# Constant products on TensorE ahead of the second to fourth turn and of the second product of the first stack

## The chip, the cores and the metric

The kernel runs on one core of a Trainium2 chip. The metric is the device time of one execution in microseconds. The kernel before takes 237.28 us, the median of two runs (237.25 and 237.31).

## The reference

One decoder layer on x of 4 sequences x 256 tokens x 256 features: three residual blocks, each behind a layer norm. The change lies in the first, a stack of eight quantised linear layers:

```python
def _quant_weight(w):
    scale = jnp.mean(jnp.abs(w)) + EPS
    return jnp.clip(jnp.round(w / scale), -1.0, 1.0) * scale
def _quant_act(x):
    s = 127.0 / (jnp.max(jnp.abs(x), axis=-1, keepdims=True) + EPS)
    return jnp.clip(jnp.round(x * s), -128.0, 127.0) / s
def layer(h, w):
    return jnp.einsum('bsh,oh->bso', _quant_act(h), _quant_weight(w)), None
y, _ = jax.lax.scan(layer, x, W)          # W: 8 x 256 x 256
...
x = x + _L0_attn_ref(_layernorm(x), W)
x = x + _L0_xattn_ref(_layernorm(x), ctx, seg, ...)   # 16 heads, latent queries and keys, rotary part
x = x + _L0_ffn_ref(_layernorm(x), w1, w2, w3)        # ternary weights, sigmoid gate
```

Each layer of the stack needs the largest absolute value of every row of the layer ahead of it, so its steps follow one another and can't be merged.

## The kernel before, in words

The 1024 tokens are eight tiles of 128 rows, taken in four groups of two tiles. The stack is run in two halves: half 0 has groups 0 and 1, half 1 has groups 2 and 3. A half has 16 steps s; step s works on layer `s // 2` for group `s % 2` of the half, so while one group is on VectorE and ScalarE the other is on TensorE. For one step the work passes through four engines:

- VectorE takes the peaks of the product in PSUM (`peaks`, line 761), and makes from them the rounding factor (`factors`, lines 771 and 779);
- ScalarE multiplies and rounds the rows into `above_magic` (`round_rows`, line 397);
- TensorE turns four 128x128 blocks of them into a PSUM bank (`turn_stack`, line 1199; line 1193 in the layer that works on two float16 halves);
- VectorE copies the turned rows to `rows_T` (`copy_turned`, line 785; ScalarE's lines 410 and 419 in the other cases);
- TensorE multiplies them with the layer's ternary weights (`multiply`, line 1214).

Each engine has its program written out by hand, in order. Between the steps of half 0, TensorE does work for the keys and values of the attention block: `key_step` (lines 1228, 1237, 1249, 1257, each split in two parts 0 and 1), whose results ScalarE copies out (`key_copy`, lines 361, 365, 369), and the totals of the weights' absolute values, a matmul with a tile of ones (`weight_totals`, line 1170). VectorE waits for the latter to set the thresholds of two layers (`thresholds`, lines 698 to 701), and only then goes on to the next peaks: in its program `thresholds(1)` stands between `factors(0, 2)` and `peaks(0, 3)`.

At the start TensorE also does work that nobody reads: 14 float16 products of 512 columns (line 1402), and `keep_awake(times)`, which multiplies the 128x128 float32 tile `ones` with itself into bank 7 so many times (line 1175). It is called twice, six times over ahead of `turn_stack(0, 0)` and twice over ahead of `multiply(0, 0)`. It waits for nothing, and nothing waits for its semaphore `array_awake`. A float32 product stands in the trace as two passes, each with its own weight load, so `keep_awake(6)` is 12 rows of the trace.

TensorE's program around the change is then:

```python
            turn_stack(0, 0)
            keep_awake(2)
            multiply(0, 0)
            ...
            for s in range(1, 6):
                turn_stack(0, s)
                key_step(s - 1, 0)
                multiply(0, s)
                key_step(s - 1, 1)
                if s == 1:
                    weight_totals(1)
```

In `...` stands the product for the rotary keys (line 1416). `turn_stack(0, 1)` writes bank 3, `turn_stack(0, 2)` bank 2, `turn_stack(0, 3)` bank 3 again. `weight_totals(1)` writes two columns of bank 5, which is otherwise free at that time.

Of the kernel before, what the change touches and what calls it, by code (L numbers as in the profile page):

```python
# [16 lines left out]
P = 128  # L17
# [27 lines left out]
def build(nc, x, w_attn, ident16, ident32, ctxT, seg, w_kvc, w_dq, w_ukqT, w_qr, w_uvT, w_kr, w_o, w12, w3, rope_q, rope_k,  # L45
          key_index, neg_eye, out):
    with ExitStack() as ctx:
        def sb(name, shape, dt):
            return ctx.enter_context(nc.sbuf_tensor(name, shape, dt))
# [47 lines left out]
        ones = sb("ones", [P, P], F32)  # L97
# [59 lines left out]
        def bank(n):  # L157
            return banks[n][:, :]

        def tile_product(i):  # L160
            return bank(i // G % 2)[:, D * (i % G):D * (i % G) + D]
# [4 lines left out]
        def turned_rows(g):  # L166
            return turn_bank(g).bitcast(F16).rearrange("p (j c) -> p j c", j=G)
# [993 lines left out]
        def _(pe):  # L1161
            def weight_totals(n):

                t = TOTALS[n]
                pe.wait_ge(stack_sums_ready, t.stop)
                if n == 2:
                    pe.wait_ge(key_step_copied, FIRST_KEYS + 2)
                elif n == 3:
                    pe.wait_ge(stack_thresholds_ready, 3)
                nc.tensor.matmul(bank(TOTALS_BANK[n])[:, t], ones[:], stack_sums[:, t], start=True, stop=True).then_inc(stack_totals_ready, 1)  # L1170

            def keep_awake(times):

                for _ in range(times):
                    last = nc.tensor.matmul(bank(7)[:, 0:P], ones[:], ones[:], start=True, stop=True)
                last.then_inc(array_awake, 1)

            def turn_stack(h, s):

                q, g = s // 2, 2 * h + s % 2  # L1180
                if g == 2:
                    pe.wait_ge(turned_copied[3] if q > 0 else turned_copied[0], q if q > 0 else L)
                elif g == 3:
                    pe.wait_ge(turned_copied[2], q + 1)
                elif q > 0:
                    pe.wait_ge(turned_copied[g], q)
                if q == HALVED:
                    pe.wait_ge(low_ready[g], 1)
                    for j in range(G):
                        for n, half_of in enumerate((row_low, row_high)):  # L1190
                            for k in range(KD):
                                c = (k * 2 + n) * P
                                last = nc.tensor.transpose(turned_rows(g)[:, j, c:c + P], half_of[:, G * g + j, k * P:(k + 1) * P], id16[:])
                    last.then_inc(turned[g], 1)
                    return
                pe.wait_ge(rounded[g], q + 1)
                for j in range(G):
                    for k in range(KD):
                        last = nc.tensor.transpose(turned_rows(g)[:, j, k * P:(k + 1) * P],  # L1199
                                                   above_halves[:, G * g + j, k * P:(k + 1) * P, 0], id16[:])  # L1200
                last.then_inc(turned[g], 1)

            def multiply(h, s):

                q, g = s // 2, 2 * h + s % 2
                pe.wait_ge(turned_copied[g], q + 1)
                if h == 0:
                    pe.wait_ge(stack_ternary_ready, q + 1)
                elif q == 0:
                    pe.wait_ge(stack_added, g - 1)  # L1210
                parts = 2 if q == HALVED else 1
                for i in range(G * g, G * g + G):
                    for n in range(parts * KD):
                        last = nc.tensor.matmul(tile_product(i), rows_T[:, i, n * P:(n + 1) * P], stack_w[:, q, n // parts, :], start=n == 0,  # L1214
                                                stop=n == parts * KD - 1)
                last.then_inc(products_ready[g], 1)
# [184 lines left out]
            for k in range(WAKE):  # L1401
                last = nc.tensor.matmul(bank(3), wake[:, 0:P], wake[:], start=True, stop=True)
            last.then_inc(array_awake, 1)
            pe.wait_ge(keyside_in, 64)
            for k in range(KD):
                last = nc.tensor.matmul(bank(6)[:, 0:B * LK], wkvc[:, k, :], ctx_T[:, k, :], start=k == 0, stop=k == KD - 1)
            last.then_inc(latent_kv_done, 1)
            weight_totals(0)
            keep_awake(6)
            pe.wait_ge(id_in, 16)  # L1410
# [3 lines that stand above are left out]
            pe.wait_ge(latent_kv_copied, 1)  # L1414
            for m in range(2):
                last = nc.tensor.matmul(bank(7)[:, B * LK * m:B * LK * (m + 1)], wkr[:, m, :], kvc[0:KVC, :], start=True, stop=True)
            last.then_inc(latent_kv_done, 1)
            for s in range(1, 6):
                turn_stack(0, s)
                key_step(s - 1, 0)  # L1420
                multiply(0, s)
                key_step(s - 1, 1)
                if s == 1:
                    weight_totals(1)
# [211 lines left out]
```

## Time and profile before

| | |
|---|---|
| median of two runs | 237.28 us |
| the profiled execution | 237.64 us |
| its span, first to last instruction | 235.8 us |
| TensorE matmuls busy | 209.1 us, 89% |
| VectorE busy | 176.8 us, 75% |
| ScalarE busy | 115.4 us, 49% |
| GpSimd busy | 36.9 us, 16% |
| mean granted clock of TensorE | 0.986 of full |

The span leaves 1.84 us of the profiled execution's time outside it. PE is TensorE's matmuls, PEld its weight loads, which run beside them; DVE is VectorE, ACT is ScalarE, POOL is GpSimd. Ends of matmuls are modelled, so successive matmuls overlap in the rows: their spacing is read from their starts, or from the weight loads. The granted clock is a share of 2.4 GHz, so 0.50 is 1.2 GHz.

### The profile page before, as it was taken

How to read it: one execution, taken by the hardware profiler on the slowest of the kernel's cores; microseconds unless marked ns; L12 is line 12 of the kernel's file. 1: busy time of each engine (PE TensorE's matmuls, PEld its weight loads, DVE VectorE, ACT ScalarE, POOL GpSimd, SP SyncE). 2: the span in 40 equal slices, each digit the busy share in tenths (PEclk: the TensorE clock that was granted, in tenths of full speed). 3: DMA queues.
4: the chain of work that ended last, by engine and by line, in shares of the span. 5: the costliest groups of instructions: out<-in, count | busy, mean ns of one | idle time of the engine just before them, and what ended most of it. 6: DMA issues, size and time to landing. Idle time of an engine off the chain costs nothing.

```text
span 235.8 us, 4161 instructions
## 1 busy us (share of the span) xinstructions
PE 209.1 (89%) x1568; PEld 145.9 (62%) x1568; DVE 176.8 (75%) x445; ACT 115.4 (49%) x228; POOL 36.9 (16%) x82
## 2 busy tenths in 40 slices
PE   7678965897999998997999889999899979789994
PEld 2554443454777685874877767978587847335562
DVE  1877875798999269698486889999988786675542
ACT  2468757265676468162473631033433535864330
POOL 2015504132001100322012030002303030000000
PEclk9799979999999999999999999999999999999999
DMA  6999700062000000000000000000000000000022
GB/s 212 397 329 421 203 0 0 3 250 118 1 3 0 3 0 0 3 0 0 3 1 3 0 1 3 0 3 0 0 4 0 0 3 0 0 0 3 1 88 89
DMA packets 5987, 12.64 MB, mean 54 GB/s; under 512 B 880, under 2 KB 3696, under 8 KB 5456
## 3 DMA queue, kind: packets, MB, share of 16 engines
q1 hardware_dynamic: 5312, 11.77, 14.0%
q10 hardware_dynamic: 656, 0.62, 0.8%
q8 instruction: 12, 0.20, 0.3%
q14 instruction: 7, 0.06, 0.1%
HBM read 11.34 MB, written 1.05 MB: 53 GB/s over the span
## 4 chain that ended last, share of the span: by engine, by line
PE 45%; DVE 28%; ACT 10%; issue 10%; DMA 3%; POOL 1%; POOLq 1%; ACTq 1%; DVEq 0%
PE bank L1324 8%; PE bank L1378 6%; PE bank L1396 5%; PE bank L1353 5%; PE bank L1214 4%; ACT above_magic L397 3%; PE bank L1308 3%; DVE arena_u L864 3%; DMA cos_sin_k<-rope_k 3%; DVE arena_o L840 3%; DVE peak L761 3%; PE bank L1294 2%; PE bank L1199 2%; DVE ssum L871 2%; DVE arena_a L840 2%
## 5 line engine op out<-in xcount | busy, mean ns | idle before, releaser
L397 ACT ACTIVATE above_magic<-bank,round_factor 128x256 f32<-128x256 f32 x56 | 23.5, 471 | 22.9 <-DVE round_factor L779 22.6
L1353 PE MATMUL bank<-absorbed_values,arena_u 128*128 128x256 f32 x128 | 29.7, 381 | 0.0
L761 DVE TENSOR_REDUCE peak<-bank 128x2 f32<-128x512 f32 x28 | 19.2, 685 | 11.7 <-PE bank L1214 11.5
L1214 PE MATMUL bank<-stack_w,rows_T 128*128 128x256 f16 x144 | 22.0, 282 | 4.6 <-DVE rows_T L785 2.3
L1353 PEld LDWEIGHTS bank<-absorbed_values,arena_u 128*128 128x128 f32 x128 | 23.5, 190 | 3.0 <-ACT arena_u L441 0.2
L663 POOL TENSOR_TENSOR arena_u<-arena_u,srec 128x1024 f32<-128x1024 f32 x8 | 15.2, 1903 | 60.8 <-DVE srec L872 60.8
L1378 PE MATMUL bank<-rows_T,stack_w 128*128 128x512 f16 (+1 forms) x96 | 22.1, 380 | 0.2 <-ACT rows_T L452 0.2
L637 POOL TENSOR_TENSOR floor_product<-peak_floor,round_factor 128x2 f32<-128x2 f32 x28 | 8.7, 309 | 81.4 <-DVE round_factor L779 72.2
L1214 PEld LDWEIGHTS bank<-stack_w,rows_T 128*128 128x128 f16 x144 | 12.6, 100 | 13.5 <-DVE rows_T L785 6.1
L441 ACT COPY arena_u<-bank 128x512 f32<-128x512 f32 x16 | 9.4, 585 | 17.7 <-PE bank L1343 17.7
L1294 PE MATMUL bank<-latent_qT,wqr 96*128 96x256 f32 x64 | 17.2, 391 | 0.7 <-ACT latent_qT L431 0.7
L1257 PE MATMUL bank<-arena_u 128*128 128x256 f32 x64 | 17.6, 393 | 0.0
L1324 PE MATMUL bank<-key_turns,arena_o 64*128 64x64 f32 x256 | 15.3, 273 | 0.8 <-DVE arena_o L840 0.8
L1378 PEld LDWEIGHTS bank<-rows_T,stack_w 128*128 128x128 f16 (+1 forms) x96 | 9.1, 100 | 10.9 <-issue 0.9
L1324 PEld LDWEIGHTS bank<-key_turns,arena_o 64*128 64x128 f32 x256 | 14.8, 188 | 1.6 <-DVE arena_o L840 1.1
L1308 PE MATMUL bank<-absorbed_keys,latent_qT 96*128 96x512 f32 x32 | 15.2, 597 | 0.6 <-DVE arena_u L864 0.6
L1324 PE MATMUL bank<-key_turns,arena_a 64*128 64x64 f32 x256 | 15.4, 273 | 0.0
L1324 PEld LDWEIGHTS bank<-key_turns,arena_a 64*128 64x128 f32 x256 | 14.9, 188 | 0.7 <-issue 0.4
L436 ACT ACTIVATE arena_u<-arena_u 128x1024 f32<-128x1024 f32 x8 | 8.4, 1056 | 11.8 <-DVE arena_u L864 11.8
L1199 PE MATMUL bank<-id,above_magic 128*128 128x128 f16 x112 | 10.9, 219 | 3.5 <-ACT above_magic L397 3.3
L1199 PEld LDWEIGHTS bank<-id,above_magic 128*128 128x128 f16 x112 | 7.3, 99 | 9.3 <-issue 7.2
L1294 PEld LDWEIGHTS bank<-latent_qT,wqr 96*128 96x128 f32 x64 | 11.1, 189 | 2.9 <-ACT latent_qT L431 1.3
(131 smaller groups left out, 385.1 us busy)
## 6 DMA issues: line engine op xcount, KB each, us to landing
arena_a<-w_attn SPq DMA_DIRECT2D x8, 256.0 KB, 7.9
arena_o<-w_o SPq DMA_DIRECT2D x2, 1024.0 KB, 13.7
arena_k<-w SPq DMA_DIRECT2D x1, 1408.0 KB, 5.8
arena_k<-w_ukqT SPq DMA_DIRECT2D x1, 1280.0 KB, 8.8
xs<-x SPq DMA_DIRECT2D x4, 256.0 KB, 7.6
out<-xs SPq DMA_DIRECT2D x8, 128.0 KB, 1.8
arena_k<-w SPq DMA_DIRECT2D x1, 640.0 KB, 6.8
row_high<-seg SPq DMA_DIRECT2D x1, 512.0 KB, 9.3
```

What stands on the lines that cost most here:

```text
L397: last = nc.scalar.activation(above_magic[:, i, :], src, ACT.Identity, scale=round_factor[:, i:i + 1], bias=MAGIC)
L663: nc.gpsimd.tensor_tensor(probs[i % 2], probs[i % 2], srec[:, i % 2, :].unsqueeze(2).to_broadcast([P, H, LK]), ALU.mult).then_inc(probs_do ...
L761: nc.vector.tensor_reduce(peak[:, t], src, axis=AX.X, op=ALU.max, apply_absolute_value=True).then_inc(peaked[g], 1)
L1199: last = nc.tensor.transpose(turned_rows(g)[:, j, k * P:(k + 1) * P], above_halves[:, G * g + j, k * P:(k + 1) * P, 0], id16[:])
L1214: last = nc.tensor.matmul(tile_product(i), rows_T[:, i, n * P:(n + 1) * P], stack_w[:, q, n // parts, :], start=n == 0, stop=n == parts * ...
L1257: last = nc.tensor.matmul(key_bank(n)[:, D * m:D * (m + 1)], latent_blocks[:, b, :], value_factors[:, 2 * j + m, :], start=True, stop=True)
L1294: last = nc.tensor.matmul(rotary_bank(k)[:, S * e:S * (e + 1)], wqr[:, 2 * R * m:2 * R * (m + 1)], latent_qT[:, S * b:S * (b + 1)], start= ...
L1308: nc.tensor.matmul(bank(3 + m), latent_qT[:, tok], absorbed_keys[:, b, 8 * m:8 * m + 8, :].rearrange("q h k -> q (h k)"), start=True, stop ...
L1324: last = nc.tensor.matmul(bank(3 + m)[:, LK * r:LK * (r + 1)], rotary_q[b % 2][half(m), n, r, pos], key_turns[half(m), b, n, :], start=Fal ...
L1353: last = nc.tensor.matmul(bank(7)[:, 0:D], probs_T[i % 2][:, P * m:P * (m + 1)], absorbed_values[:, i // 2, m, :], start=m == 0, stop=m == ...
L1378: last = nc.tensor.matmul(gate_bank(n, m)[0:rows(j)], ff_w12_ternary[:, k // 2, F * m + P * j:F * m + P * j + rows(j)], ff_rows_T[:, k % 2 ...
L1396: last = nc.tensor.matmul(result(i), hidden_parts[c][r, n, j, t], ff_w3_ternary[r, j, :], start=j == 0 and n == 0, stop=j == FJ - 1 and n ...
```

## The change

`keep_awake` is given a second argument, the bank that it writes, and is called four times more, in the loop over steps 1 to 5: seven products into bank 5 ahead of `turn_stack(0, 1)`, two into bank 5 ahead of `multiply(0, 1)`, two into bank 2 ahead of `turn_stack(0, 2)` and two into bank 2 ahead of `turn_stack(0, 3)`. That is 13 products more, 26 passes of 128 columns.

```diff
-            def keep_awake(times):
+            def keep_awake(times, b=7):
 
                 for _ in range(times):
-                    last = nc.tensor.matmul(bank(7)[:, 0:P], ones[:], ones[:], start=True, stop=True)
+                    last = nc.tensor.matmul(bank(b)[:, 0:P], ones[:], ones[:], start=True, stop=True)
                 last.then_inc(array_awake, 1)
...
             for s in range(1, 6):
+                if s < 4:
+                    keep_awake((7, 2, 2)[s - 1], (5, 2, 2)[s - 1])
                 turn_stack(0, s)
                 key_step(s - 1, 0)
+                if s == 1:
+                    keep_awake(2, 5)
                 multiply(0, s)
                 key_step(s - 1, 1)
                 if s == 1:
```

TensorE's order before, from the product for the rotary keys (L1416) to the turn of step 3; L1199 is a turn, L1228 half a key step, L1214 a product of the stack, L1170 the totals:

```order
L1416 MATMUL bank7<-kvc,wkr 128x256 x2
L1199 MATMUL bank3<-id16,above_magic 128x128 x4
L1228 MATMUL bank6<-arena_k 64x96 x4
L1214 MATMUL bank1<-stack_w,rows_T 128x256 x4
L1228 MATMUL bank6<-arena_k 64x96 x4
L1170 MATMUL bank5<-stack_sums,ones 128x2
L1199 MATMUL bank2<-id16,above_magic 128x128 x4
L1228 MATMUL bank7<-arena_k 64x96 x4
L1214 MATMUL bank0<-stack_w,rows_T 128x256 x4
L1228 MATMUL bank7<-arena_k 64x96 x4
L1199 MATMUL bank3<-id16,above_magic 128x128 x4
```

The same stretch of TensorE's order with the change; L1175 is `keep_awake`:

```order
L1416 MATMUL bank7<-kvc,wkr 128x256 x2
L1175 MATMUL bank5<-ones 128x128 x7
L1199 MATMUL bank3<-id16,above_magic 128x128 x4
L1228 MATMUL bank6<-arena_k 64x96 x4
L1175 MATMUL bank5<-ones 128x128 x2
L1214 MATMUL bank1<-stack_w,rows_T 128x256 x4
L1228 MATMUL bank6<-arena_k 64x96 x4
L1170 MATMUL bank5<-stack_sums,ones 128x2
L1175 MATMUL bank2<-ones 128x128 x2
L1199 MATMUL bank2<-id16,above_magic 128x128 x4
L1228 MATMUL bank7<-arena_k 64x96 x4
...
```

Nothing is moved past anything else; four pieces are put in. The last of them follows directly:

```order
L1214 MATMUL bank0<-stack_w,rows_T 128x256 x4
L1228 MATMUL bank7<-arena_k 64x96 x4
L1175 MATMUL bank2<-ones 128x128 x2
L1199 MATMUL bank3<-id16,above_magic 128x128 x4
```

It stands between the second half of key step 1 and the turn of step 3. The programs of the other engines and of the queues are the same.

## Rows read from the trace of the kernel before

**Rows 1.** The page's heads: span, busy times, granted clock in 40 slices.

```profile
span 235.8 us, 4161 instructions
PE 209.1 (89%) x1568; PEld 145.9 (62%) x1568; DVE 176.8 (75%) x445; ACT 115.4 (49%) x228; POOL 36.9 (16%) x82
PEclk9799979999999999999999999999999999999999
```

**Rows 2.** Stretches: bounds and length in us, busy times, clock, DMA share, GB/s.

```profile
8.90:12.10 3.20, 3.20 (x14) 2.92 (x13) 2.91 (x11) 1.46 (x5) 0.45 (x2) 0.50 0.98 411
15.30:22.50 7.20, 4.91 (x58) 3.24 (x58) 5.52 (x18) 6.26 (x14) 3.31 (x8) 1.00 1.06 414
29.20:32.60 3.40, 1.37 (x16) 0.69 (x12) 3.16 (x13) 2.01 (x6) 0.19 (x1) 1.00 0.00 0
32.80:36.00 3.20, 3.20 (x20) 2.27 (x20) 2.03 (x6) 1.94 (x5) 0.10 (x1) 0.50 0.00 0
38.30:40.90 2.60, 0.04 (x1) 0.00 (x0) 1.04 (x4) 1.80 (x5) 1.23 (x3) 1.00 0.00 0
60.00:150.00 90.00, 85.07 (x685) 65.18 (x684) 70.94 (x174) 45.77 (x90) 13.47 (x34) 1.00 0.01 1
```

**Rows 3.** TensorE's weight loads: L1175's (ns min/median/max), then in time from 12.8 us.

```profile
L1175 PEld LDWEIGHTS bank<-ones x16: 190/332/333, 10.3 to 13.2; 128*128 128x128 f32 x16
...
12.82 0.53 PEld L1175 LDWEIGHTS bank<-ones 128*128 128x128 f32 x4
14.10 0.73 PEld L1416 LDWEIGHTS bank<-kvc,wkr 64*128 64x128 f32 x4 [0.21 <-issue]
16.26 0.23 PEld L1199 LDWEIGHTS bank<-id,above_magic 128*128 128x128 f16 x4 [1.43 <-ACT above_magic L397]
```

**Rows 4.** TensorE's matmuls in time, 10 to 23 us.

```profile
10.32 2.50 PE L1175 MATMUL bank<-ones 128*128 128x128 f32 x12
...
16.26 0.40 PE L1199 MATMUL bank<-id,above_magic 128*128 128x128 f16 x4 [1.03 <-ACT above_magic L397]
16.87 0.55 PE L1228 MATMUL bank<-arena_k 128*64 128x96 f32 x8 [0.21 <-ACT absorbed_values L389]
17.35 0.61 PE L1214 MATMUL bank<-stack_w,rows_T 128*128 128x256 f16 x4
17.89 0.55 PE L1228 MATMUL bank<-arena_k 128*64 128x96 f32 x8
18.37 0.38 PE L1170 MATMUL bank<-stack_sums,ones 128*128 128x2 f32 x2
18.62 0.38 PE L1199 MATMUL bank<-id,above_magic 128*128 128x128 f16 x4
18.93 0.55 PE L1228 MATMUL bank<-arena_k 128*64 128x96 f32 x8
20.40 0.61 PE L1214 MATMUL bank<-stack_w,rows_T 128*128 128x256 f16 x4 [0.92 <-DVE rows_T L785]
21.63 0.38 PE L1199 MATMUL bank<-id,above_magic 128*128 128x128 f16 x4
```

**Rows 5.** VectorE, 16 to 23 us, and the weight load ahead of the turn of step 3.

```profile
16.70 0.42 DVE L785 TENSOR_SCALAR rows_T<-bank 128x512 f16<-128x512 f16 x1 [0.45 <-PE bank L1199]
18.80 0.16 DVE L698 TENSOR_SCALAR stack_scales<-bank 128x2 f32<-128x2 f32 x1 [0.73 <-PE bank L1170]
19.93 0.42 DVE L785 TENSOR_SCALAR rows_T<-bank 128x512 f16<-128x512 f16 x1
21.60 0.24 PEld L1199 LDWEIGHTS bank<-id,above_magic 128*128 128x128 f16 x4 [0.29 <-issue]
22.05 0.42 DVE L785 TENSOR_SCALAR rows_T<-bank 128x512 f16<-128x512 f16 x1 [0.31 <-PE bank L1199]
```

**Rows 6.** TensorE's matmuls in time, 31 to 38 us.

```profile
31.46 0.27 PE L1193 MATMUL bank<-id,row_low 128*128 128x128 f16 x2 [1.50 <-DVE row_low L801]
...
32.74 1.89 PE L1214 MATMUL bank<-stack_w,rows_T 128*128 128x256 f16 x8 [0.68 <-ACT rows_T L410]
35.41 1.01 PE L1237 MATMUL bank<-kvc,arena_u 64*96 64x256 f32 x4
36.35 1.05 PE L1214 MATMUL bank<-stack_w,rows_T 128*128 128x256 f16 x8
```

## The prediction

> **What bounds the kernel now.** I read the page's heads first, for the span, the engines' shares and the granted clock in slices; then the clock by stretches; then TensorE's and VectorE's rows in order of time from 10 to 23 us, where the change puts its work; last the same rows from 29 to 38 us.
>
> TensorE is busy 209.1 of 235.8 us [rows 1], so over the whole kernel it is the fullest engine. In the stretch that the change touches it isn't: from 15.3 to 22.5 us it is busy 4.91 of 7.20 us, VectorE 5.52, ScalarE 6.26 [rows 2]. There no engine is full; one step hands to the next (peaks, factor, rounding, turn, copy, product), and what counts is how late each hand-over is. The reader is to see in [rows 4] which TensorE rows follow the one before at once and which carry an idle time with a releaser. The first half of key step 0 at 16.87 waited for ScalarE; from there the product of step 1 (17.35), the second key half (17.89), the totals (18.37) and the turn of step 2 (18.62) follow one another with no idle time. The product at 20.40 sat idle 0.92 us, waiting for VectorE's copy. On VectorE's side [rows 5] the thresholds at 18.80 came after 0.73 us of idleness, waiting for exactly those totals, and the copy at 22.05 after 0.31 us, waiting for the turn of step 3. So in two places TensorE is late and VectorE waits for it; all that VectorE does later, the peaks of the next product first, stands behind these waits.
>
> The other thing that the name `keep_awake` points to is the clock. The granted clock is 0.50, which is 1.2 GHz, in two stretches only: 8.9 to 12.1 us and 32.8 to 36.0 us [rows 2], the two sevens of the clock row [rows 1]. Between them, in 15.3 to 22.5 us, it is 1.00 (2.4 GHz) already without the new products. Nothing that the change could speed up there is slow in this trace.
>
> **The change, part by part.** It removes nothing and moves nothing. It adds 13 products, 26 passes.
>
> Price of a pass. The four weight loads of the old `keep_awake(2)` take 0.53 us, one of them at the full clock 0.19 (the shortest of this line's loads), so they are (0.53 - 0.19) / 3 = 0.113 us apart at the full clock [rows 3]. The upper bound is the older twelve, most of them at the low clock: 2.50 / 12 = 0.21 us [rows 4]. Since the clock in the touched stretch is 1.00, I take 0.113. Two products are then 4 x 0.113 = 0.45 us (at most 0.83), seven are 14 x 0.113 = 1.58 us (at most 2.9).
>
> *Seven ahead of the turn of step 1.* What hides them is the wait for ScalarE's rounding: the weight loads idle 1.43 us ahead of that turn, until 16.26 [rows 3]. The 14 loads need 1.58 us and one more spacing of 0.11, so the turn goes out some 0.26 us later, at 16.5. Its copy on VectorE idled 0.45 us for this turn [rows 5] and goes from 16.70 to 16.96, ending at 17.38. The key half behind the turn waited for ScalarE until 16.87 and had 0.21 us of slack [rows 4], so it starts at 16.9. On the path this term is 0 to 0.05 us, because the next one covers the later copy; without that cover it would be 0.1 (17.38 and the hand-over of 0.06, against 17.35). I take 0.
>
> *Two ahead of the product of step 1.* They sit behind the key half, which ended at 17.35 as the product started. Nothing covers them: product, second key half and totals go 0.45 us later, and so do the thresholds, from 18.80 to 19.25, with the peaks of step 3, the copy at 19.93 and the product at 20.40 behind them. VectorE can't hide it, it was idle here. **0.45 us on the path.**
>
> *Two ahead of the turn of step 2.* The turn would go from 18.62 to 18.62 + 0.45 + 0.45 = 19.5 and end 0.38 later, at 19.9. The copy that needs it is now due at 19.93 + 0.45 = 20.4. It is hidden, with 0.5 us to spare, and the key half behind it ends in what was the idle time of 0.92 us ahead of 20.40. **0 us**; with that cover gone it would be 0.45.
>
> *Two ahead of the turn of step 3.* TensorE's weight loads idled 0.29 us before this turn [rows 5], of which I count 0.21 as free (some 0.08 is the hand-over that stays). 0.45 - 0.21 = 0.24 us later, and VectorE's copy behind it was idle 0.31 us waiting for this very turn, so the copy inherits all of it. **0.24 us on the path.**
>
> Sum: 0.45 + 0.24 = 0.69 us. Behind 22.5 us I see nothing that would swallow it: the loads of weights are the only work with fixed times, and the DMA share is 0.00 or 0.01 in the stretches from 29.2 us that are shown [rows 2]; every idle time there names another engine of the same chain. The stages from 60 us on have TensorE busy 85.07 of 90 us [rows 2] and just start later. So the span goes from 235.8 to 236.5, the profiled execution from 237.64 to 238.3, and the median of the runs, 0.36 us below the profiled one, from 237.28 to 237.97: **238.0 us**, 0.3% slower. Bounds of this sum: 0 where VectorE and ScalarE had more slack than the rows tell, 0.83 + 0.62 = 1.45 where the passes run at 1.2 GHz.
>
> **The rivals.** *The late fall of the clock goes away and pays for the delay.* The fall at 32.8 us follows a stretch, 29.2 to 32.6, in which TensorE is busy 1.37 of 3.40 us [rows 2], with idle times of 1.50 and 0.68 us [rows 6]. Yet an idle time of 2.60 us, from 38.3 to 40.9, is followed by no fall [rows 2]. So it isn't the length of one gap; where the gap lies in time counts too. With everything 0.7 us later the gaps lie elsewhere, and the clock may stay up. What that gives: the eight passes of the product at 32.74 take 1.89 us and the same eight at 36.35 take 1.05 [rows 6], 0.84 less. The second set of turns then waits for VectorE instead, and up to the product at 36.35 I follow a gain of 0.7 us: the copy of the turned rows, due from 35.52, would come at about 34.9. 0.69 - 0.7 leaves 0: 237.3 us, not slower. For it: the gaps ahead of the fall are plain in the rows, and a shift of 0.7 us is half of the longer one. Against it: one trace can't show whether the next execution would have its fall at this place at all.
>
> The Trainium skill bears on this in "TensorE: Matmul & The Clock Gate", section "What's actually happening": the activity monitor's periods run freely and don't start anew with a kernel. By that rule a shift of 0.7 us buys nothing on average, since the next execution meets the gaps at another place anyway, and the sum stays at 238.0; no row here shows which it is.
>
> *The clock does fall between 15 and 22 us in the timed executions, and the products prevent it.* A fall of the size of [rows 6] costs 0.7 us, about what the products cost; this too ends at 237.3. Against it: clock 1.00 in all of that stretch, and TensorE busy 68% of it [rows 2].
>
> *The delay moves a fall into a stretch where TensorE is the bound.* Slower. The low clock lasts some 3.4 us each time (8.9 to 12.1 and 32.8 to 36.0 lie inside); where TensorE is busy throughout, as from 60 us, half of that is lost: 1.7 us on top, 239.7 us. It decides as soon as a gap of the later stages lies worse than before; those stages now show 1.00 with few gaps, so I hold it unlikely. It isn't slower by over 2% even so: that would need 4.7 us, nearly three such falls.
>
> *The products cost less than worked out,* because the hand-overs overlap: 237.4 to 237.6. This is the lower part of the first case's own range.
>
> **How the numbers follow.** The delay stands as summed, 237.6 to 238.4: 0.55. The clock gives it back, in one way or the other, 237.0 to 237.5: 0.35. A further or displaced fall, 238.5 to 239.7: 0.10. The likeliest is 238.0. The range 237.0 to 238.8 leaves out a little of the last case and of gains past 237.0. Two per cent is 4.7 us, about what a measurement of this kernel can tell from no change; no case comes near it on either side: 0.01 faster, 0.98 within, 0.01 slower.
>
> **What would show it.** Right: L1175 has 42 passes for 16; the turn of step 1 starts near 16.5, the product of step 1 near 17.8, the thresholds' first row near 19.25, the product of step 2 near 20.85, the turn of step 3 near 22.3, and the copy behind it near 22.75. Clock 1.00 from 15.3 to 22.5 as before. Wrong: the thresholds' row within 0.1 us of 18.80 (the products are hidden after all), passes 0.2 us apart, or a product of eight passes around 33.4 us that takes 1.05 us rather than 1.89, which is the first rival, with the span then back at 235.8.

## The result, and the profile after

Over all its executions the changed kernel takes 239.94 us (median of 36, 237.03 to 243.00); the kernel before, run beside it on the same chip, takes 240.19 us (median of 35, 235.89 to 243.21). The ratio of the two is 1.0068 with a 95% interval of 1.0041 to 1.0095: slower, by less than 2%. That comparison leaves out executions more than 1.5% above the fastest of their kernel; here those are mostly executions in which the clock fell often, which is why both views are given. The forecast was 238.0 us in a range of 237.0 to 238.8, 0.3% slower. The time lies outside the range, and so does the time of the kernel before: the 237.25 and 237.31 us that the forecast started from were near the low end of what that kernel does. By the ratio the sign was right and the change is far from 2%. Over all executions the two don't differ clearly: by medians the changed kernel is 0.25 us faster, by means (240.26 against 239.87, standard errors 0.23 and 0.36) 0.4 us slower.

What spreads the times is the clock. Every execution lists its mean granted clock, and the times go up in steps with it. The clock is at 1.2 GHz (0.50) in some stretches of 3.4 us, at times two or three of them in a row; each begins with what the prediction calls a fall, or goes on from the one ahead. Half of the clock for 3.4 us of 236 is 0.0072 of mean clock. The table counts low stretches by that step, rounded (so one that only just begins at the end of the kernel counts as none), over 76 executions of the kernel before (70 beside the experiments, 6 of run e1) and 49 of the change (37 of the result, its profiled one among them, and 12 of run e11):

| low stretches in the execution | before: executions, mean us | change: executions, mean us |
|---|---|---|
| 0 | 2, 236.06 | 1, 237.03 |
| 1 | 11, 237.12 | 4, 238.33 |
| 2 | 10, 238.18 | 24, 239.67 |
| 3 | 8, 239.56 | 10, 241.03 |
| 4 | 13, 240.69 | 7, 241.86 |
| 5 | 28, 242.13 | 3, 242.85 |
| 6 | 4, 243.10 | none |
| mean number, mean time | 3.57, 240.26 | 2.55, 240.29 |

At an equal number of low stretches the change is 0.7 to 1.5 us slower. But it has one less of them on average, and each costs 1.24 us (slope of the line through the 76) or 1.15 (through the 49). The two nearly cancel in the mean. The table takes several chips together, and the kernel before has 4.2, 2.7 and 3.4 low stretches on average on the three of them (23, 11 and 36 executions). On the chip of run e11 alone it is 3.4 before against 2.5 with the change, and the mean is 239.99 against 240.30 us, 0.3 slower with the change and about 0.5 of error. Both comparisons on one chip thus have the change 0.3 to 0.4 us slower in the mean, and neither tells that from no difference.

The heads of the changed kernel's page answer to [rows 1]:

```profile
span 239.5 us, 4213 instructions
PE 213.5 (89%) x1594; PEld 150.2 (63%) x1594; DVE 176.2 (74%) x445; ACT 115.5 (48%) x228; POOL 36.9 (15%) x82
PEclk9999999999999999999999999999859999979999
```

There are 26 more matmuls. This execution, 241.3 us, has three low stretches, none of them where the trace before had its two. The stretches answer to [rows 2]; columns as there:

```profile
14.60:22.50 7.90, 7.51 (x82) 6.15 (x82) 5.13 (x17) 6.13 (x13) 3.31 (x8) 1.00 1.05 409
22.50:172.00 149.50, 135.40 (x1083) 98.41 (x1084) 122.41 (x318) 75.57 (x156) 27.97 (x62) 1.00 0.08 26
172.10:178.80 6.70, 6.70 (x41) 6.07 (x40) 3.64 (x6) 2.92 (x5) 0.00 (x0) 0.50 0.00 1
209.60:212.90 3.30, 3.30 (x14) 1.84 (x15) 2.26 (x4) 1.86 (x4) 0.00 (x0) 0.50 0.00 0
```

From 14.6 to 22.5 us TensorE is now busy 7.51 of 7.90 us. The clock is full there and up to 172 us, then low for 6.8 us and again for 3.4.

The execution reached the stack 0.65 us sooner than the one before, which had a low stretch at 8.9 us. So I count from the start of the rounding of step 1 on ScalarE, 15.30 before and 14.65 after (line 397; ScalarE's rows of the kernel before, then after):

```profile
15.30 0.91 ACT L397 ACTIVATE above_magic<-normed,round_factor 128x256 f32<-128x256 f32 x2 [2.12 <-DVE round_factor L779]
```

```profile
14.65 0.91 ACT L397 ACTIVATE above_magic<-normed,round_factor 128x256 f32<-128x256 f32 x2 [1.36 <-DVE round_factor L779]
```

TensorE's matmuls after, in time, which answer to [rows 4] and [rows 6]:

```profile
14.50 1.83 PE L1175 MATMUL bank<-ones 128*128 128x128 f32 x14
16.17 0.39 PE L1199 MATMUL bank<-id,above_magic 128*128 128x128 f16 x4
16.49 0.55 PE L1228 MATMUL bank<-arena_k 128*64 128x96 f32 x8
16.97 0.71 PE L1175 MATMUL bank<-ones 128*128 128x128 f32 x4
17.52 0.60 PE L1214 MATMUL bank<-stack_w,rows_T 128*128 128x256 f16 x4
...
18.77 0.69 PE L1175 MATMUL bank<-ones 128*128 128x128 f32 x4
19.30 0.39 PE L1199 MATMUL bank<-id,above_magic 128*128 128x128 f16 x4
19.61 0.55 PE L1228 MATMUL bank<-arena_k 128*64 128x96 f32 x8
20.56 0.61 PE L1214 MATMUL bank<-stack_w,rows_T 128*128 128x256 f16 x4 [0.39 <-DVE rows_T L785]
21.10 0.55 PE L1228 MATMUL bank<-arena_k 128*64 128x96 f32 x8
21.58 0.71 PE L1175 MATMUL bank<-ones 128*128 128x128 f32 x4
22.13 0.39 PE L1199 MATMUL bank<-id,above_magic 128*128 128x128 f16 x4
...
33.12 1.05 PE L1214 MATMUL bank<-stack_w,rows_T 128*128 128x256 f16 x8 [0.68 <-ACT rows_T L410]
```

and VectorE's, which answer to [rows 5]:

```profile
16.59 0.42 DVE L785 TENSOR_SCALAR rows_T<-bank 128x512 f16<-128x512 f16 x1 [1.00 <-PE bank L1199]
18.95 0.16 DVE L698 TENSOR_SCALAR stack_scales<-bank 128x2 f32<-128x2 f32 x1 [0.98 <-PE bank L1170]
20.09 0.41 DVE L785 TENSOR_SCALAR rows_T<-bank 128x512 f16<-128x512 f16 x1
22.55 0.42 DVE L785 TENSOR_SCALAR rows_T<-bank 128x512 f16<-128x512 f16 x1 [0.65 <-PE bank L1199]
```

From the rounding of step 1 to the turn of step 1 it was 16.26 - 15.30 = 0.96 us and is 16.17 - 14.65 = 1.52. To the product of step 1 it was 2.05 (2.06 in unrounded starts) and is 2.87; to the thresholds 3.50, now 4.30; to the turn of step 3 6.33, now 7.48; to the product of step 6, the last before the old trace's second low stretch, 32.74 - 15.30 = 17.44, now 33.12 - 14.65 = 18.47. So the products cost 1.03 us, not 0.69. At the turn of step 3 the delay was 7.48 - 6.33 = 1.15 us; 0.12 of it is gone by the product of step 6. VectorE's idle times ahead of the three rows that waited for TensorE have all grown, from 0.45, 0.73 and 0.31 to 1.00, 0.98 and 0.65.

### The profile page after: what moved, and what is told of

Read it like the earlier page. It is cut to its first block, busy times and chain, and to the rows that moved or that the text cites. A ratio compares the mean times of both kernels' runs of the same rounds, so it can differ in the third digit from the quotient of the medians.

```text
span 239.5 us, 4213 instructions
## 1 busy us (share of the span) xinstructions
PE 213.5 (89%) x1594; PEld 150.2 (63%) x1594; DVE 176.2 (74%) x445; ACT 115.5 (48%) x228; POOL 36.9 (15%) x82
## 3 DMA queue, kind: packets, MB, share of 16 engines
HBM read 11.34 MB, written 1.05 MB: 52 GB/s over the span
## 4 chain that ended last, share of the span: by engine, by line
PE 45%; DVE 29%; issue 10%; ACT 10%; DMA 2%; POOL 1%; POOLq 1%; SPq 0%; DVEq 0%
PE bank L1324 8%; PE bank L1378 7%; PE bank L1353 4%; PE bank L1396 4%; PE bank L1214 4%; ACT above_magic L397 3%; PE bank L1308 3%; DVE peak L761 3%; DVE arena_o L840 2%; PE bank L1343 2%; PE bank L1294 2%; DMA arena_a<-w_attn 2%; PE bank L1199 2%; DVE arena_u L864 2%; DVE ssum L871 2%
## 5 line engine op out<-in xcount | busy, mean ns | idle before, releaser
L1353 PE MATMUL bank<-absorbed_values,arena_u 128*128 128x256 f32 x128 | 30.7, 390 | 0.0
L761 DVE TENSOR_REDUCE peak<-bank 128x2 f32<-128x512 f32 x28 | 19.2, 684 | 11.0 <-PE bank L1214 10.9
L1353 PEld LDWEIGHTS bank<-absorbed_values,arena_u 128*128 128x128 f32 x128 | 24.4, 197 | 3.3 <-ACT arena_u L441 0.2
L1214 PE MATMUL bank<-stack_w,rows_T 128*128 128x256 f16 x144 | 21.1, 274 | 4.4 <-DVE rows_T L785 2.0
L1378 PE MATMUL bank<-rows_T,stack_w 128*128 128x512 f16 (+1 forms) x96 | 23.2, 394 | 0.0
L1214 PEld LDWEIGHTS bank<-stack_w,rows_T 128*128 128x128 f16 x144 | 12.3, 98 | 12.8 <-DVE rows_T L785 5.8
L1324 PE MATMUL bank<-key_turns,arena_o 64*128 64x64 f32 x256 | 16.2, 284 | 0.8 <-DVE arena_o L840 0.8
L1324 PEld LDWEIGHTS bank<-key_turns,arena_o 64*128 64x128 f32 x256 | 15.7, 198 | 1.6 <-DVE arena_o L840 1.1
L1343 PE MATMUL bank<-id,arena_u 128*128 128x128 f32 x64 | 11.1, 300 | 2.7 <-POOL arena_u L663 1.4
L849 DVE TENSOR_REDUCE smax<-bank 128x8 f32<-128x512 f32 x16 | 10.4, 686 | 4.0 <-PE bank L1324 4.0
L1199 PE MATMUL bank<-id,above_magic 128*128 128x128 f16 x112 | 10.9, 219 | 2.5 <-ACT above_magic L397 2.5
```

What stands on the lines that cost most here:

```text
L761: nc.vector.tensor_reduce(peak[:, t], src, axis=AX.X, op=ALU.max, apply_absolute_value=True).then_inc(peaked[g], 1)
L1324: last = nc.tensor.matmul(bank(3 + m)[:, LK * r:LK * (r + 1)], rotary_q[b % 2][half(m), n, r, pos], key_turns[half(m), b, n, :], start=Fal ...
L1343: last = nc.tensor.transpose(bank(6)[:, m * P:(m + 1) * P], probs[i % 2][:, 8 * part + 2 * m:8 * part + 2 * m + 2, :].rearrange("p h k -> ...
L1353: last = nc.tensor.matmul(bank(7)[:, 0:D], probs_T[i % 2][:, P * m:P * (m + 1)], absorbed_values[:, i // 2, m, :], start=m == 0, stop=m == ...
L1378: last = nc.tensor.matmul(gate_bank(n, m)[0:rows(j)], ff_w12_ternary[:, k // 2, F * m + P * j:F * m + P * j + rows(j)], ff_rows_T[:, k % 2 ...
```

## The experiments

The theories. A: the products are a delay, set by the passes that nothing hides. B: they keep the clock up, and pay for themselves so. For most runs I give the distance from the rounding of step 1 to the product of step 6 in its trace (17.44 before, 18.47 with the change), and the executions' times and numbers of low stretches. A low stretch between the two rows is part of the distance, so only traces without one there show the delay by itself. e1 to e4 ran on one chip, e5 to e8 on a second, e9 to e12 on a third, each group with the kernel before beside it. "Four or more" is how many executions had at least four.

**e1, the kernel before again.**

> The kernel before, unchanged, to have the granted clock of each of its executions; the record of the kernel before has times only (235.89 to 243.21 us). Theory A (the products are a pure delay, and the clock falls at places that differ from execution to execution, in both kernels alike): the times here fall into steps by mean granted clock, 0.0072 of clock and about 1.2 us for each fall, as in the kernel after (237.03 us at 1.000, 238.3 at 0.993, 239.6 at 0.986, 241.0 at 0.979, 241.8 at 0.972), each step 0.7 to 1.2 us lower than there. Theory B (the products keep the clock up and pay for themselves): at the same clock the two kernels agree within 0.3 us, and this one has the lower mean clock. Numbers: A 236.0 / 237.3 / 238.6 / 239.9 us at 1.000 / 0.993 / 0.986 / 0.979; B 237.0 / 238.3 / 239.6 / 241.0.

Six executions: 236.90 at one stretch, 238.03 at two, 240.78 at four, 241.48 to 241.79 at five. With the 70 that ran beside the experiments, the line through them is 235.83 + 1.24 us for each stretch; the change's two samples together give 237.36 + 1.15. At equal clock they don't agree within 0.3 us, and the kernel before has the lower mean clock all the same. So A holds for the delay and B for the number of falls: the theories aren't exclusive. Distance 32.66 - 15.21 = 17.45. Its trace has its low stretches at 8.4 and 206.3 us, where the first trace had 8.8 and 32.7.

**e2, the same passes with few columns.**

```diff
-                    keep_awake((7, 2, 2)[s - 1], (5, 2, 2)[s - 1])
+                    keep_awake((7, 2, 2)[s - 1], (5, 2, 2)[s - 1], 2)    # 2 columns
```

(and the same in the call ahead of the product of step 1; the third argument is the number of columns)

> The four new calls with 2 columns in place of 128: the same number of passes and of weight loads, a sixty-fourth of the columns. Theory A (pure delay, set by passes and their weight loads at 0.11 us): the thresholds' first row stays as late against the rounding of step 1 as with the change, the time at a given clock is within 0.2 us of the change's, and the share of executions with a given number of falls is the same. Theory B (their columns keep the clock up): more falls than with the change, a mean clock lower by 0.002 or more, 0.4 us or more slower over all executions. A third possibility: passes of 2 columns are nearer together (0.07 us), which takes a third of the delay away, 0.3 us faster at a given clock.

243.54 to 248.04 us, mean 244.84; 6.2 low stretches on average, all six executions with five or more. The kernel before beside it had 4.2. The passes stay as far apart: the turn of step 1 starts 1.44 us after the rounding, against 1.52. In its trace the clock falls at 19.2 us and stays low for 10.2 us. The stretches:

```profile
15.00:19.10 4.10, 4.10 (x41) 3.28 (x42) 2.91 (x9) 2.93 (x7) 1.24 (x4) 1.00 1.08 404
19.30:29.30 10.00, 10.00 (x62) 6.26 (x60) 4.98 (x16) 4.90 (x11) 3.32 (x7) 0.50 0.88 298
```

TensorE's rows are busy 4.10 of 4.10 us ahead of this fall. A row counts as busy from its start to its modelled end, however few columns it streams. So at the same number of passes and nearly the same delay, 2 columns don't do what 128 do; with the delay and without the 128 columns the clock is worse than it was. Which of the two makes it worse than before isn't shown.

**e3, twice as many.**

```diff
-                    keep_awake((7, 2, 2)[s - 1], (5, 2, 2)[s - 1])
+                    keep_awake((14, 4, 4)[s - 1], (5, 2, 2)[s - 1])
...
-                    keep_awake(2, 5)
+                    keep_awake(4, 5)
```

> The four calls with 14, 4, 4 and 4 products in place of 7, 2, 2 and 2. Theory A: each further pass of 0.113 us that nothing hides comes on top: seven more products ahead of the turn of step 1 are 1.58 us, two more ahead of the product of step 1 are 0.45, two more ahead of the turn of step 3 are 0.45, those ahead of the turn of step 2 hidden: 2.5 us slower than the change at a given clock, 3.2 to 3.6 us slower than before. Theory B: the same delay, but with a higher mean clock, so less than 2 us slower than the change over all executions.

Twelve executions, mean 241.99, 1.8 low stretches, none with four or more. At two stretches 242.26 us, 2.6 more than the change. Distance to the product of step 6: 35.56 - 14.54 = 21.02, 2.55 more than the change: A's 2.5. Further falls saved are 0.7 of a stretch against the change on other chips, 0.8 us: much too little for the cost.

**e4, without the seven.**

```diff
-                if s < 4:
+                if 1 < s < 4:
```

> The change without the seven products ahead of the turn of step 1. By the prediction's sum these cost nothing: the same time as with the change at a given clock (within 0.1 us), and the product of step 1 starts at the same distance from the rounding of step 1. By the trace of the kernel after they delay the turn by 0.56 us and the key half behind it by 0.27: then this kernel is 0.3 to 0.4 us faster than the change at a given clock, and 0.7 us slower than before. Theory B: without them the clock falls more often, mean clock lower by 0.002.

Distance 32.89 - 14.69 = 18.20, so the seven cost 0.27 us when the rest is there. Mean 240.25 over twelve, 2.6 low stretches; four of twelve have four or more, against 18 of 23 for the kernel before beside it (4.2 stretches, 241.17 us). So without the seven, too, many stretches are rarer. At two stretches 239.56, 0.1 us from the change, which is less of a difference than the trace shows; at this size the times of a dozen executions don't resolve it, the trace does.

**e5, only the two ahead of the product of step 1.**

```diff
-                if s < 4:
-                    keep_awake((7, 2, 2)[s - 1], (5, 2, 2)[s - 1])
```

> Of the change only the two products ahead of the product of step 1. Theory A (delay, by hand-overs): the delay is 0.45 to 0.54 us at a given number of falls, and stays so through the stack. Theory B2 (a fall between 15 and 20 us that then lasts for three stretches of low clock in a row, as the one with 2 columns showed at 19.2 us, is what makes executions of the kernel before have four and five falls; products in that stretch prevent it): fewer executions with four or more falls than with the kernel before (18 of 23), but more than with the change (8 of 37), because the gap ahead of the turn of step 1 is still open. If instead any 0.45 us of shift does it, the count of falls is the change's.

Six executions, mean 241.59, 3.8 low stretches, three with four or more. The kernel before beside e5 to e8 had mean 239.33, 2.7 low stretches, four or more in 4 of 11: this piece alone is no better than before. Its trace has the fall at 16.9 us, low for 10.2 us:

```profile
14.50:16.90 2.40, 1.15 (x14) 0.59 (x12) 1.87 (x7) 1.97 (x5) 0.55 (x2) 1.00 1.09 379
17.00:27.10 10.10, 9.70 (x58) 6.00 (x58) 5.23 (x16) 5.17 (x12) 4.21 (x9) 0.50 1.03 358
```

Ahead of it TensorE was busy 1.15 of 2.40 us: the gap before the turn of step 1, left open here. The distance to the product of step 6 is 36.37 - 14.91 = 21.46. Less 17.44 and the 0.54 us that e4 shows for this piece (product of step 1 at 17.29 - 14.69 = 2.60, against 2.06), the low clock cost 3.5 us.

**e6, only the two ahead of the turn of step 2.**

> Of the change only the two products ahead of the turn of step 2, which the prediction counted as hidden. Theory A: no delay, the same time as the kernel before at a given number of falls (within 0.15 us), the product of step 2 at the same distance from the rounding of step 1 (5.11 us). Theory B2: the gap between 19.5 and 20.4 us is filled in part, so fewer executions with four or more falls than before. If so this is the change's gain without its cost.

Distance 32.10 - 14.66 = 17.44, to the hundredth that of the kernel before. The piece that the prediction counted as hidden is hidden. Mean 239.33 over six, 2.5 low stretches, two with five. Six executions don't tell whether it helps the clock.

**e7, only the seven.**

> Of the change only the seven products ahead of the turn of step 1. Theory A by the prediction's sum: no delay, or 0.1 us with the next piece gone; by the trace of the kernel after: 0.27 us, since the key half goes out 0.27 us later. Theory B2: the gap of 1.0 us ahead of the turn of step 1 is what lets the clock fall: then executions with four or more falls get as rare as with the change (8 of 37). The kernel without the seven had them in 4 of 12, so I expect only a part of it: about half of the executions.

Distance 32.64 - 14.75 = 17.89, 0.45 us on their own. None of six has four or more low stretches (1.8 on average), mean 239.10, against 4 of 11, 2.7 and 239.33 for the kernel before beside it. Of the three pieces run alone it is this one, in the longest gap, that goes with the fewest falls. With six executions that is a hint and no more: e8, with this gap open, has none with four or more either, and e4, without the seven, has few.

**e8, the gaps elsewhere.** Against the kernel before:

```diff
-WAKE = 14
+WAKE = 20
...
+            keep_awake(6, 2)
             turn_stack(0, 6)
+            keep_awake(2, 3)
             multiply(0, 6)
...
                 turn_stack(0, s)
+                if s == 8:
+                    keep_awake(9, 3)
...
+            keep_awake(8, 4)
             turn_norms(3)
```

> The kernel before with products in its idle gaps elsewhere, and none between 15 and 22 us: 20 instead of 14 products at the start, six ahead of the turn of step 6 (gap of 1.49 us), two ahead of the product of step 6 (0.68), nine ahead of the key step behind the turn of step 8 (2.60) and eight ahead of the last turn of the feed-forward's rows (2.22). Theory A (delay alone): all of it lies in gaps, so 0 to 0.5 us slower. Theory B: the falls seen in the traces at 8 to 9, 32, 41 and 206 to 214 us go away, two falls fewer on average, each worth 1.2 us, and the mean goes 2 us lower; executions with a fall between 15 and 22 us stay as frequent.

Mean 237.90 over six, 1.5 low stretches, none with four or more; at none 236.1, at one 237.4, as the kernel before. The kernel before beside it had 2.7 and 239.33 us over eleven. So 1.2 falls fewer, not two, and no delay at an equal number; the means differ by 1.4 us with about 1.0 of error, so this run alone doesn't prove the gain. Its trace still has a fall at 16.2 us, with the gap open there.

**e9, hidden products only.** Five products ahead of the turn of step 1, two ahead of the turn of step 2, one ahead of the product of step 2. Against the kernel before:

```diff
+                if s < 3:
+                    keep_awake((5, 2)[s - 1], (5, 2)[s - 1])
                 turn_stack(0, s)
                 key_step(s - 1, 0)
+                if s == 2:
+                    keep_awake(1, 3)
                 multiply(0, s)
```

> The kernel before with only as many products as the gaps between 15 and 21 us hold by the traces so far: five ahead of the turn of step 1 (ten passes, 1.2 us, for a gap of 1.1), two ahead of the turn of step 2 and one ahead of the product of step 2 (gap of 0.92). None ahead of the product of step 1 or the turn of step 3. Theory A (delay): at most 0.1 us at a given number of falls; the thresholds' row 3.50 to 3.60 us after the rounding of step 1, the product of step 2 at 5.1 to 5.2. Theory B2: executions with four or more falls, 21 of 33 with the kernel before, go down to a third or fewer, and the mean is 1 to 2 us below the kernel before on the same chip. If the part ahead of the product of step 1 is what keeps the clock, they stay at half or more.

Distance 32.09 - 14.64 = 17.45: no delay, and the thresholds come 3.50 us after the rounding as before. One of twelve executions has four low stretches, none more; 2.0 on average. Mean 238.71 against 239.99 for the 36 of the kernel before in that group, of which 19 had four or more; the ratio, formed as in the result, is 0.9916 (0.9868 to 0.9963). The part ahead of the product of step 1, which costs most, isn't needed.

**e10, e9 and e8 together.**

> The hidden products of the run above and the products in the later gaps together. Theory A: no delay at a given number of falls. Theory B2: the mean number of falls at or below 1, mean time 236.5 to 237.5 us, 2.5 to 4 us (1 to 1.6%) below the kernel before over all its executions, and below the change by as much.

Distance 31.83 - 14.38 = 17.45. Seven of twelve executions have no whole low stretch, at 236.21 us on average; 0.92 stretches on average. Mean 237.33 (standard error 0.41), median 236.65; the kernel before beside it mean 239.99 (0.35), median 240.22. That is 2.7 us or 1.1% better, and better than the change by 3.0 us. The ratio is 0.9941 (0.9883 to 0.9999), and so doesn't hold all of what was gained. The trace, in which the clock is full until 1.1 us before the end:

```profile
PE 214.9 (92%) x1640; PEld 152.0 (65%) x1640; DVE 176.5 (75%) x445; ACT 115.6 (49%) x228; POOL 37.0 (16%) x82
PEclk9999999999999999999999999999999999999999
```

```profile
14.60:22.50 7.90, 7.60 (x80) 5.39 (x80) 6.18 (x21) 6.84 (x16) 3.67 (x9) 1.00 1.06 409
```

TensorE is busy 7.60 of 7.90 us, as full as with the change, but ScalarE and VectorE are busy for longer in it (6.84 and 6.18 us, against 6.13 and 5.13). The stretch covers a later part of the work here, since nothing delays the stack; in the kernel before they are at 6.26 and 6.15 in the same stretch.

**e11, the change again.**

> The change itself beside the two above and the kernel before on one chip. At a given number of falls 1.0 to 1.3 us slower than the kernel before; falls 2.6 on average against 3.7; mean over all executions within 0.7 us of the kernel before.

Mean 240.30 over twelve, median 239.95, 2.5 low stretches; nine of twelve have exactly two, at 239.73. Ratio 1.0043 (1.0001 to 1.0085), distance 33.18 - 14.71 = 18.47. It repeats the result.

**e12, the change and e8's gaps.**

> The change and the products in the later gaps together. Theory A: the delay stays, so it is 1.0 to 1.2 us slower than the run with hidden products and the later gaps at a given number of falls. Theory B2: it has as few falls as that run (1 or fewer on average), so over all executions too it is about 1 us slower. If it has clearly fewer falls, the products that cost time are worth some of it.

Distance 33.15 - 14.69 = 18.46. Ten of twelve executions have no low stretch, at 237.21 us; 0.33 on average, mean 237.65. Against e10 at none, 237.21 - 236.21 = 1.00 us: this is the cleanest measure of what the change's products cost, and it agrees with 1.03 from the traces. These twelve had fewer low stretches than e10's (0.33 against 0.92, worth 0.7 us), so over all executions e12 is 0.3 us behind e10, not 1 as expected. Ten without a low stretch against seven, and 0.3 us with errors of 0.30 and 0.41 in the two means, are too little to say that the products that cost time keep the clock any better.

**e13 to e16, the kernel before four times more.** So far no trace showed an execution of the kernel before with the clock falling between 15 and 22 us. These four were run for that.

> The kernel before once more, for its trace alone. If its executions with four to six falls are those in which the clock falls between 15 and 22 us and stays low for about 10 us, such an execution shows a granted clock of 0.50 from 16 to 20 us until some 10 us later. If they come from elsewhere, such an execution shows its falls behind 30 us and 1.00 from 15 to 30.

> As the run above: an execution of 240 us or more with a low clock of about 10 us from between 16 and 20 us, or, if the account is wrong, without it. Executions below 239 us show none there either way.

> As the run above: an execution of 240 us or more with a low clock of about 10 us from between 16 and 20 us, or, if the account is wrong, without it. Executions below 239 us show none there either way.

> As the run above: an execution of 240 us or more with a low clock of about 10 us from between 16 and 20 us, or, if the account is wrong, without it. Executions below 239 us show none there either way.

The first, 240.28 us: low from 17.4 to 24.2, from 34.4 and from 208.5 us. The third, 238.38 us: low from 15.5 to 18.9 and from 206.6. The second, 240.75 us: low from 171.5 to 178.3 and from 209.1. The fourth, 241.14 us: from 32.0, from 171.9 to 178.7 and from 209.4. The stretches of the first:

```profile
14.60:17.30 2.70, 1.49 (x18) 0.96 (x20) 2.22 (x7) 2.63 (x7) 1.04 (x3) 1.00 1.05 374
17.50:24.10 6.60, 6.20 (x44) 3.70 (x41) 4.12 (x14) 4.28 (x10) 2.70 (x6) 0.50 1.05 413
24.30:34.30 10.00, 7.31 (x60) 3.82 (x58) 8.18 (x26) 6.67 (x17) 3.19 (x7) 1.00 0.39 97
34.50:37.80 3.30, 3.28 (x19) 1.75 (x17) 2.78 (x7) 2.22 (x6) 0.89 (x3) 0.50 0.00 0
```

and of the third:

```profile
12.50:15.40 2.90, 1.68 (x9) 1.00 (x10) 2.77 (x8) 1.52 (x5) 0.55 (x2) 1.00 0.86 299
15.50:18.80 3.30, 3.28 (x25) 2.03 (x23) 1.34 (x4) 1.95 (x6) 1.53 (x3) 0.50 1.08 402
```

So in the kernel before the clock does fall between 15 and 22 us: in two of these four. It cost 34.03 - 14.64 - 17.44 = 1.95 us in the first and 33.11 - 14.42 - 17.44 = 1.25 in the third, by the same distance. The expectation's dividing line at 239 us was wrong, though: the third has its fall at 238.38, and two executions above 240 don't have it. Executions with many low stretches have them in several places, 172 to 178 and 206 to 212 us among them, where this change does nothing. The low stretch of some 10 us was seen only in e2 and e5, not in the kernel before; 6.8 us is the longest there in this part.

## Why the prediction was wrong, and where it was right

**Its base, the step that failed.** "The median of the runs, 0.36 us below the profiled one" took two runs and a trace as the kernel's time. The trace had two low stretches, and the table has 238.18 us for two and 237.12 for one: these were good executions of a kernel that mostly has more. Over 35 executions the median is 240.19, 2.9 us higher. From the right base the same sum gives 240.19 + 0.69 = 240.9, about 0.9 us above the measured 239.94, and the range moved with it, 239.9 to 241.7, only just holds that. So this step put the time out of the range; the sum behind it was 0.34 us too small, which is the second failure, taken apart below. With the measured delay the base gives 240.19 + 1.03 = 241.2, and the 1.3 us down to 239.94 are what about one low stretch less is worth. The hint was in the section on the clock: two falls after gaps of TensorE, and a longer gap without a fall, told that it was partly chance; the rival said that one trace can't show whether the next execution has its fall at this place. The range didn't act on it.

**"Nothing that the change could speed up there is slow in this trace."** True of the trace, wrong as a reason. The rival that the clock falls between 15 and 22 us in other executions is what happens: e13 and e15, two of six traces of the kernel before, show such falls. That the products prevent it fits what was seen, without being proved trace by trace: the change's two traces and those of e3, e4, e7, e9, e10 and e12 have none there, but none in eight against two in six can still be chance. What is clear is that executions with four or more low stretches are rarer, 10 of 49 with the change and 1 of 12 in e9 against 45 of 76 and 19 of 36. Which falls these executions are spared isn't shown, since only one execution of each run has a trace. A fall there was priced at 0.7 us and costs 1.25 for one stretch, 1.95 for two, 3.5 for three in a row. Fewer falls pay for most of the delay in the mean over all executions; the two comparisons on one chip leave 0.3 to 0.4 us, within their errors.

**The late fall that a shift would move.** The sign that the prediction named for this rival did come: the product at 33.12 us takes 1.05 us, not 1.89. The gain that was to come with it didn't: the span is 239.5, with three low stretches from 172 us on. The rival took one trace's fall for the kernel's: in six traces of the kernel before the first fall is at 8.8, 8.4, 17.4, 171.5, 15.5 and 32.0 us. The rule quoted from the Trainium skill ("TensorE: Matmul & The Clock Gate", "What's actually happening"), that the monitor's periods run freely, agrees with that spread. The price worked out for that fall was right: with the product of step 6 as start, the product of step 7 follows 36.35 - 32.74 = 3.61 us later in the low execution and 35.49 - 32.66 = 2.83 in e1's, 0.78 us more (forecast 0.7); in e16, low from 32.0, it follows 35.72 - 32.24 = 3.48 later, 0.65 more.

**A fall moved into the later stages.** The change's trace has low stretches at 172.0 and 209.6 us that the first trace of the kernel before hasn't. It doesn't take the delay to have them: e14 and e16, the kernel before, are low from 171.5 and 171.9, and from 209.1 and 209.4. Such a fall was priced at 1.7 us. From line 1311's products near 168 us to the first of line 1378's it is 189.76 - 168.64 = 21.12 us in the first trace and 191.62 - 167.64 = 23.98 in e14: 2.86 us for two stretches in a row, 1.43 each. The prediction held these stages for the safe ones, as they showed 1.00 in its one trace.

**The price of a pass, 0.113 us.** Right as a spacing of loads, too low for a piece. In the trace after, four passes put 17.52 - 16.97 = 0.55 us ahead of the product, 0.54 by e4's distance, where 0.45 was forecast: the first of the four rows is 0.38 us long and the others 0.275, which with a spacing of 0.11 makes 0.38 - 0.275 + 4 x 0.11 = 0.55.

**The seven, forecast at 0.** Wrong: 0.27 us with the rest, 0.45 alone. The forecast had the turn 1.2 us after the rounding's start, and even "without that cover" only 0.1 us on the path. The first of the 14 came only 0.15 us ahead of the rounding (14.50 against 14.65), not 0.36, and the 14 took 16.17 - 14.50 = 1.67 us. The turn came at 1.52, and the key half behind it, for which 0.21 us of slack had been counted, at 1.84 instead of 1.57. With five products (e9) the turn comes at 15.72 - 14.64 = 1.08 and the delay is gone.

**The two ahead of the turn of step 2, 0.** Right, to 0.01 us (e6).

**The two ahead of the turn of step 3, 0.24.** The size came out, in part by luck: e4 has 18.20 - 17.44 = 0.76 us for its three pieces; less 0.54 for the first and 0 for the second, 0.22. At the turn itself the piece costs more. In the change's trace the product of step 2 is 5.91 - 5.10 = 0.81 us late and the turn of step 3 1.15, so 0.34 for this piece, and 0.12 is given back further on.

**The sum.** 0.69 against 1.03 in the traces and 1.00 between e12 and e10. 0.27 of the 0.34 missing is the seven, the rest the longer piece ahead of the product of step 1. "Behind 22.5 us I see nothing that would swallow it" was wrong by 0.12 us: the delay is 1.15 at the turn of step 3, 24.26 - 14.65 less 23.83 - 15.30 = 1.08 at the turn of step 4, and 1.03 at the product of step 6. VectorE's copy of step 4 (24.26 us before, 24.68 after) waited 0.24 us for its turn before and waits 0.16 with the change, so part of the delay falls into waiting time that was there anyway.

What stays open: whether the executions that the change spares many low stretches are those with a fall between 15 and 22 us; which piece does it (six executions each for e5 to e7, and e4 against e7); and what leads to the fall at 172 us, which this study didn't touch.

## What to carry to other kernels

Ask of a trace with a granted clock below 1 whether it is one draw of many: list clock and time of a few dozen executions, and compare two kernels at an equal number of low stretches and in the mean, since the two answer different questions. Constant products that keep TensorE's clock belong only where it idles anyway, and fewer than the gap seems to hold (five here, not seven); then they cost nothing, and all the falls they prevent are gain (e10, 1.1%). Put them into every long gap of the kernel, the late ones too: a low stretch at 206 us cost 1.24 us here, one at 32 us 0.65 to 0.78.

## What the runs showed of the hardware that was not expected

The same products with 2 columns instead of 128 went with a worse clock than no products at all: 6.2 low stretches against 4.2 in the kernel before beside it, with TensorE's rows busy 4.10 of 4.10 us before the fall.

The clock also fell in a stretch with little idle time: in e14, at 171.5 us, after 3.2 us in which TensorE's rows were busy 2.57, many of them products of 64 columns on half the rows (line 1324). In e16 it was 2.41 of 3.20, in the change's trace 2.49. The stretches of e14's trace:

```profile
168.20:171.40 3.20, 2.57 (x46) 2.58 (x48) 3.20 (x7) 0.00 (x0) 1.42 (x1) 1.00 0.00 0
171.80:178.20 6.40, 6.40 (x37) 5.74 (x38) 3.41 (x6) 2.97 (x5) 0.00 (x0) 0.50 0.02 4
```

What a low stretch costs depends on its place: 0.78 us at 32.7, where the engines take turns and part of the loss is hidden, 1.25 at 15.5, 1.43 each for the two from 171.5, and 1.24 at 206.3 (from line 1378's second group to its last, 223.51 - 192.67 = 30.84 us in e1 against 223.12 - 193.52 = 29.60 in the first trace of the kernel before). The average over all places is 1.24 too.
